# Queries and keys of the neighbourhood attention loaded with eight transfers of eight rows in place of four transfers of sixteen

## The chip, the cores and the metric

The kernel runs on one Trainium2 chip, as one program on 8 cores. A time is that of the slowest core in microseconds (us), from the start of the program to its end. All numbers in this part of the document come from the times of the kernel before and from one profiled execution of it, of which the slowest core, core 7, is shown.

## The reference, cut to what matters

The whole network is a neighbourhood attention on an image of 2 x 64 x 56 x 56, a triplet gate, an attention, a mixture of experts, another attention and another mixture of experts. The change lies in the first of them, which in the reference is:

```python
sh = _window_start(H, K)            # K = 7: the 7 x 7 window around each pixel, clipped at the edges
sw = _window_start(W, K)
ri = sh[:, None] + jnp.arange(K)[None, :]
ci = sw[:, None] + jnp.arange(K)[None, :]
kw = k[:, :, ri[:, :, None, None], ci[None, None, :, :], :]
vw = v[:, :, ri[:, :, None, None], ci[None, None, :, :], :]
attn = jnp.einsum('bnhwd,bnhiwjd->bnhwij', q, kw)
attn = attn + bias[None]
a = jax.nn.softmax(attn.reshape(B, NH, H, W, K * K), axis=-1)
out = jnp.einsum('bnhwij,bnhiwjd->bnhwd', a, vw)
```

There are B = 2 batches, 8 heads and 8 channels in a head; q, k and v come from one projection of the normalised input.

## The kernel before, in words

Every core computes the whole of the neighbourhood attention. A first step, `project_natten`, makes queries and keys on TensorE and stores them in HBM in the scratch tensor `scratch_na_qk`, each as two parts (`hi` and `lo`) whose sum is the value, so that a product of full precision can be taken in fast passes. It also makes the values and keeps them on the chip.

Then `natten` goes through 8 heads, 2 batches in each, and 28 tiles of 112 queries in each batch: 448 tiles, one after the other. For a tile TensorE multiplies the queries, `QS[b]`, with 280 keys of `KS[b]` around them (`scores`, L434), VectorE adds bias and mask and takes the least value (L543), ScalarE takes the exponential (L511), TensorE turns the result in three pieces (L445), ScalarE or VectorE copies it from PSUM (L499 and L494), and TensorE weighs the values with it (`weigh`, L463), for four tiles at a time, eight tiles behind the scores. GpSimd makes the bias tables of the next head from a gathered table (L418).

`QS[b]` and `KS[b]` have one buffer for each batch. Its first 32 partitions hold four copies of the head's eight rows, 3136 numbers (12,544 bytes) each: queries `hi, hi, lo, lo` against keys `hi, lo, hi, lo`, so that one matmul sums the four products. The loads are in SyncE's program (L400). For a head and a batch SyncE first waits until TensorE has weighed the last tile that used the buffer before (`weighed`); after that it issues four transfers of 16 rows each, queries and keys for two halves in turn. The transfers for batch 0 of a head are issued while batch 1 of the head before is being computed, and the other way round. TensorE waits for them ahead of the first score of a batch (`qk_loaded[b]`), 16 times in all. The gathered table of the head (`na_gathered`, L389), for which GpSimd waits, is issued by SyncE ahead of the loads for batch 0 of its head.

A transfer's source is written as `[[copies], [N, 8], [1, N]]`: the first dimension walks over two copies (step 0 for the queries, step `part` for the keys), the second over eight rows. Its target is a slice of 16 partitions.

Of the kernel before, what the change touches and what calls it, by code (L numbers as in the profile page):

```python
# [13 lines left out]
F32 = mybir.dt.float32  # L14
# [5 lines left out]
B, C, HH, WW = 2, 64, 56, 56  # L20
N = HH * WW
# [272 lines left out]
def natten(nc, core, wqk, wv, qk, rpb_pad, mask_in, w_proj, b_proj):  # L294
# [7 lines left out]
    hd = C // HEADS  # L302
# [4 lines left out]
    HEADS_PER = HEADS  # L307
# [15 lines left out]
    def place(s):  # L323

        return s // HT, s // NQT % B, s % NQT
    with ExitStack() as ctx:
        held = StageSemaphores(nc, ctx)

        def sem(what):
            return held(f"na_{what}")  # L330

        def sb(what, shape, dt=F32):
            return ctx.enter_context(nc.sbuf_tensor(f"na_{what}", shape, dt))
# [5 lines left out]
        QS, KS = ([sb(f"{w}{b}", [P, N], F32R) for b in range(B)] for w in ("QS", "KS"))  # L339
# [5 lines left out]
        qk_loaded = [sem(f"qk_loaded{b}") for b in range(B)]  # L345
# [20 lines left out]
        def by_dve(s):  # L366

            return s % (4 * SIDE) in (1, 4, 6, 9, 11, 13, 15)
# [3 lines left out]
        def wait_turned_copy(eng, i, s):  # L372


            mine = sum(by_dve(k) for k in range(s + 1))
            if by_dve(s):
                eng.wait_ge(t_copied_dve, DVE_TILES * i + mine)
            else:
                eng.wait_ge(t_copied_act, (NT - DVE_TILES) * i + s + 1 - mine)
        with nc.Block() as block:  # L380
            @block.sync
            def _(sp):
                sp.dma_start(mask[:], mask_in).then_inc(mask_loaded, 16)
                for i in range(PASSES):
                    for hp in range(HEADS_PER):
                        h = HEADS_PER * i + hp

                        sp.wait_ge(bias_ready, h + 1)
                        sp.dma_start(gathered[:].rearrange("p y x -> p (y x)"), bass.AP(rpb_pad.tensor, h * (BH * BW), [[BW, QY], [1, QX], [1, GY * BW]])  # L389
                                     ).then_inc(bias_loaded, 16)  # L390
                        for b in range(B):


                            sp.wait_ge(weighed, HT // SIDE * h + UG * (b + 1) + 1)
                            part, row = P * N, hd * N
                            for half in range(2):
                                at = slice(2 * hd * half, 2 * hd * (half + 1))

                                for dst, first, copies in ((QS, half * part, [0, 2]), (KS, C * N, [part, 2])):
                                    sp.dma_start(dst[b][at, :].bitcast(F32), bass.AP(  # L400
                                        qk.tensor, h * row + b * 2 * part + first, [copies, [N, hd], [1, N]])
                                    ).then_inc(qk_loaded[b], 16)

            @block.gpsimd
            def _(pool):
# [17 lines left out]
            @block.tensor  # L423
            def _(pe):
                def scores(i, s):
                    hp, b, t = place(s)
                    if t == 0:
                        pe.wait_ge(qk_loaded[b], 64 * (HEADS_PER * i + hp + 1))
                    if s >= BANKS:

                        pe.wait_ge(biased, NT * i + s - BANKS + 1)
                    ty, tx = divmod(t, TILES_X)
                    k = KS[b][:].rearrange("p (y x) -> p y x", x=WW)
                    pe.matmul(psS[0:QT, s % BANKS, 0:KT], QS[b][:, QT * t:QT * t + QT],  # L434
                              k[:, FIRST_Y[ty]:FIRST_Y[ty] + KY, FIRST_X[tx]:FIRST_X[tx] + KX],
                              start=True, stop=True).then_inc(s_ready, 1)

                def turn(i, s):
                    pe.wait_ge(exp_done, NT * i + s + 1)
                    if i == 0 and s == 0:  # L440
                        pe.wait_ge(idle_done, 1)
                    if s >= BANKS:
                        wait_turned_copy(pe, i, s - BANKS)
                    for n, r in enumerate(CHUNK_ROWS):
                        mm = pe.transpose(psT[0:KX * r, s % BANKS, QT * n:QT * n + QT],  # L445
                                          S[:, s % RING, VR * n:VR * n + KX * r], core.ident[0:QT, 0:QT])
                    mm.then_inc(t_ready, 1)

                def weigh(i, g):
                    f, k = half_of[g]  # L450
                    if k == 0 and f >= 1:

                        pe.wait_ge(o_taken, NH * i + f)
                    hp, b, t0 = place(SIDE * g)
                    tiles = range(SIDE * g, SIDE * g + SIDE)
                    for dve_copies in (True, False):
                        wait_turned_copy(pe, i, max(s for s in tiles if by_dve(s) == dve_copies))
                    for n, r in enumerate(CHUNK_ROWS):
                        for c in range(SIDE):
                            ty, tx = divmod(t0 + c, TILES_X)  # L460
                            v = V_BLOCKS.index((FIRST_Y[ty] + VY * n, FIRST_X[tx]))
                            first = HEADS * VN_NA * (B * v + b) + VN_NA * (HEADS_PER * i + hp)
                            mm = pe.matmul(psO[VT * c:VT * c + VT, QT * k:QT * k + QT], V_all[0:KX * r, first:first + VT],  # L463
                                           probT[0:KX * r, (SIDE * g + c) % T_RING, QT * n:QT * n + QT],
                                           start=(n == 0), stop=(n == len(CHUNK_ROWS) - 1), skip_group_check=True)
                    mm.then_inc(weighed, 1)

                def turn_outputs(i, f):
                    pe.wait_ge(o_taken, NH * i + f + 1)

                    pe.wait_ge(o_done, NH * i + f + 1)
                    for k in range(halves[f][1]):
                        mm = pe.transpose(psU[0:QT, P * k:P * k + P], OT[:, f % 2, QT * k:QT * k + QT], core.ident[:])
                    mm.then_inc(o_turned, 1)

                for i in range(PASSES):
                    for s in range(NT + WEIGH + 4):
                        if s < NT:
                            scores(i, s)
                        if TURN <= s < NT + TURN:  # L480
                            turn(i, s - TURN)
                        done = s - WEIGH + 1
                        if 0 < done <= NT and done % SIDE == 0:
                            weigh(i, done // SIDE - 1)
                        for f in range(NH):
                            if s == last_tile[f] + WEIGH + 3:
                                turn_outputs(i, f)
# [1630 lines left out]
```

## Time and profile before

| | us |
|---|---|
| median of 3 runs | 2803.38 |
| lowest and highest of them | 2713.22, 2858.24 |
| time of the profiled execution | 2698.62 |
| span of its slowest core, first to last instruction | 2696.8 |
| spans of the other cores | 2682.9 to 2696.2 |
| the tiles of the neighbourhood attention, first to last score | 110.8 to 509.6 |

The profile names a group of instructions by its line, engine, operation and tiles, with how many there are, how long they took, how long the engine sat idle ahead of them and what ended that idle time. SPq is the queue in which SyncE issues transfers: the time of such a row is that of issuing, not of moving the data. The granted clock of TensorE (PEclk) is 1.00 at 2.4 GHz and 0.50 at 1.2 GHz. DMA share is the busy part of the core's 16 DMA engines, and GB/s what they moved.

### The profile page before, as it was taken

The numbers are of one execution on the slowest core, as the hardware profiler recorded it, in microseconds if no ns is written. First come the engines' busy times: TensorE is split into PE (matmuls) and PEld (weight loads), VectorE is DVE, ScalarE is ACT, GpSimd is POOL, SyncE is SP. The second block draws the span as 40 slices with busy tenths as digits, with TensorE's granted clock in tenths as the row PEclk, the third lists the DMA queues.
The fourth block names the chain that finished last, engine by engine and source line by source line (L and its number), as shares of the span: only waits on it lengthen the run. The fifth ranks groups of instructions, "written<-read, shape, count | busy, mean of one in ns | idle before, by whom it ended". The sixth has DMA issues, their size and how long they took to land. (4 is left out here: it accounts for less than half of the span.)

```text
span 2696.8 us, 47108 instructions; the slowest of 8 cores (2682.9 to 2696.8 us)
## 1 busy us (share of the span) xinstructions
PE 2331.4 (86%) x16365; PEld 1367.1 (51%) x16365; DVE 1742.0 (65%) x4106; ACT 1483.5 (55%) x3217; POOL 877.1 (33%) x807
## 2 busy tenths in 40 slices
PE   3688888746999999999999999999676996999994
PEld 2577677534554554545455454545245555555542
DVE  4576676553877778787777877777134553888752
ACT  4377777512466666666666666666412552466661
POOL 1100110001566666666666666666400001100000
PEclk9798898855899999999999999999876895899995
DMA  4110110023001001010100101010113002000001
GB/s 149 52 42 37 44 38 36 14 36 65 4 12 43 17 12 49 12 48 13 45 18 12 48 12 48 12 43 18 49 53 65 1 1 59 4 18 14 15 19 26
DMA packets 97830, 87.59 MB, mean 32 GB/s; under 512 B 65176, under 2 KB 87674, under 8 KB 96034
## 3 DMA queue, kind: packets, MB, share of 16 engines
q1 hardware_dynamic: 97594, 84.59, 11.2%
q8 instruction: 131, 2.15, 0.3%
q14 instruction: 105, 0.86, 0.1%
HBM read 46.35 MB, written 26.63 MB: 27 GB/s over the span
## 5 line engine op out<-in xcount | busy, mean ns | idle before, releaser
L1432 ACT ACTIVATE a_prob<-a_psS 128x448 f32<-128x448 f32 (+1 forms) x1800 | 874.2, 536 | 556.6 <-PE a_psS L1340 545.0
L1462 DVE TENSOR_REDUCE a_part_max<-a_psM 128x1 f32<-128x448 f32 (+1 forms) x1600 | 1005.8, 674 | 261.3 <-PE a_psM L1325 254.7
L1233 POOL TENSOR_TENSOR a_sums<-a_prob 128x448 f32<-128x448 f32 x672 | 763.9, 1142 | 480.2 <-ACT a_prob L1432 476.5
L1340 PE MATMUL a_psS<-a_QS,a_KS 128*128 128x448 f32 (+1 forms) x1800 | 704.0, 404 | 14.4 <-DMA a_QS<-a_neg 9.0
L1325 PE MATMUL a_psM<-a_KS,a_QS 96*128 96x448 f32 (+1 forms) x1792 | 645.7, 390 | 21.2 <-DVE a_part_max L1462 14.8
L1340 PEld LDWEIGHTS a_psS<-a_QS,a_KS 128*128 128x128 f32 x1800 | 335.4, 189 | 453.3 <-ACT a_prob L1432 381.3
L1355 PE MATMUL a_psO<-a_prob,a_V 128*32 128x448 f32 (+1 forms) x3456 | 406.4, 542 | 0.0
L1325 PEld LDWEIGHTS a_psM<-a_KS,a_QS 96*128 96x128 f32 (+1 forms) x1792 | 337.2, 191 | 104.3 <-DVE a_part_max L1462 73.3
L511 ACT ACTIVATE na_S<-na_S,na_low 112x280 f32<-112x280 f32 x448 | 224.2, 524 | 122.3 <-DVE na_low L543 120.1
L434 PE MATMUL na_psS<-na_KS,na_QS 128*112 128x280 f32 x448 | 179.7, 403 | 70.3 <-DMA na_KS<-scratch_na_qk 70.1
L445 PE MATMUL na_psT<-ident,na_S 112*100 112x112 f32 (+1 forms) x1344 | 217.2, 277 | 10.8 <-ACT na_probT L499 8.8
L445 PEld LDWEIGHTS na_psT<-ident,na_S 112*100 112x100 f32 (+1 forms) x1344 | 154.4, 133 | 25.8 <-issue 13.0
L1366 PE MATMUL a_psD<-a_sums,a_ones 128*32 128x448 f32 x1344 | 161.1, 551 | 0.0
L964 POOL MEMSET m_Taug<- 1x3136 f32 (+1 forms) x2 | 3.4, 1724 | 399.0 <-POOLq L95 399.0
L434 PEld LDWEIGHTS na_psS<-na_KS,na_QS 128*112 128x112 f32 x448 | 85.8, 192 | 92.2 <-DMA na_KS<-scratch_na_qk 73.7
L1355 PEld LDWEIGHTS a_psO<-a_prob,a_V 128*32 128x32 f32 x3456 | 68.1, 108 | 120.6 <-issue 83.1
L543 DVE CUSTOM_DVE_ANT_0 na_S<-na_psS,T 112x280 f32<-112x280 f32 x224 | 96.5, 445 | 44.0 <-issue 42.9
L543 DVE CUSTOM_DVE_ANT_0 na_S<-na_psS,R 112x280 f32<-112x280 f32 x224 | 96.6, 445 | 40.7 <-issue 39.2
L1895 DVE TENSOR_TENSOR m_hidden<-m_gelu,m_pw 128x392 f32<-128x392 f32 x136 | 70.7, 560 | 65.4 <-PE m_pw L1784 54.5
L1455 DVE TENSOR_TENSOR a_KS<-a_psM,a_KS 32x448 fp32r<-32x448 f32 x112 | 67.8, 616 | 68.0 <-ACT a_KS L1410 67.2
L1831 ACT ACTIVATE m_gelu<-m_pu,m_b1s 128x392 f32<-128x392 f32 x136 | 73.3, 584 | 69.4 <-PE m_pu L1777 69.0
L1312 PE MATMUL a_psM<-a_Tk,a_parts 128*128 128x448 f32 x336 | 98.9, 389 | 12.5 <-PEq L95 10.9
(273 smaller groups left out, 2136.6 us busy)
## 6 DMA issues: line engine op xcount, KB each, us to landing
scratch_a_part<-a_O SPq DMA_DIRECT2D x56, 224.0 KB
a_sides<-scratch_a_part SPq DMA_DIRECT2D x8, 1568.0 KB, 8.2
scratch_na_qk<-np_parts SPq DMA_DIRECT2D x14, 448.0 KB, 2.6
na_QS<-scratch_na_qk SPq DMA_DIRECT2D x32, 196.0 KB
na_KS<-scratch_na_qk SPq DMA_DIRECT2D x32, 196.0 KB
scratch_a_den<-a_D SPq DMA_DIRECT2D x224, 1.8 KB
a_QS<-a_neg SPq DMA_DIRECT2D x200, 0.5 KB, 2.1
a_rec<-scratch_a_rec SPq DMA_DIRECT2D x8, 392.0 KB
```

Of the source, the lines that this page charges most:

```text
L434: pe.matmul(psS[0:QT, s % BANKS, 0:KT], QS[b][:, QT * t:QT * t + QT], k[:, FIRST_Y[ty]:FIRST_Y[ty] + KY, FIRST_X[tx]:FIRST_X[tx] + KX], st ...
L445: mm = pe.transpose(psT[0:KX * r, s % BANKS, QT * n:QT * n + QT], S[:, s % RING, VR * n:VR * n + KX * r], core.ident[0:QT, 0:QT])
L511: act.activation(S[:, s % RING, :], S[:, s % RING, :], ACT.Exp, scale=-1.0, bias=low[:, s % RING:s % RING + 1]).then_inc(exp_done, 1)
L543: dve.tensor_tensor_reduce(S[:, s % RING, :], psS[0:QT, s % BANKS, 0:KT], bias[hp % 2][:, place_of(*divmod(t, TILES_X)), :], 1.0, 3.0e38, ...
L1233: pool.tensor_tensor(sums[:, k % SUMS, :], prob[:, n % PROBS, :], prob[:, (n + 1) % PROBS, :], ALU.add).then_inc(paired, 1)
L1312: mm = pe.matmul(psM[:, bank + i, 0:wd], parts[:, u, int(x == "k"), half, :], src[:, wd * j:wd * (j + 1)], start=(half == 0), stop=(half = ...
L1325: mm = pe.matmul(psM[0:QC, bank + i, 0:KB], QS[u % 2][SPLIT_ROWS, QC * c:QC * (c + 1)], KS[u % 2][SPLIT_ROWS, KB * kb:KB * (kb + 1)], star ...
L1340: pe.matmul(psS[:, n % RING, 0:TB], KS[u % 2][:, P * c:P * (c + 1)], QS[u % 2][:, TB * s:TB * (s + 1)], start=True, stop=True).then_inc(s_ ...
L1355: mm = pe.matmul(psO[COL * i:COL * (i + 1), 0:TB], values(g, c), prob[:, (NCH * g + c) % PROBS, :], start=(r == 0), stop=False, skip_group ...
L1366: mm = pe.matmul(psD[COL * i:COL * (i + 1), 0:TB], ones[:], sums[:, (PAIRS * g + SIDES * r + i) % SUMS, :], start=(r == 0), stop=False, sk ...
L1432: act.activation(prob[:, n % PROBS, :], psS[:, n % RING, 0:TB], ACT.Exp, scale=scale).then_inc(exp_done, 1)
L1462: dve.tensor_reduce(part_max[0:QC, seg[0] % 2, at:at + len(pairs)], psM[0:QC, bank:bank + len(pairs), 0:KB], AX.X, ALU.max).then_inc(item_ ...
```

## The change

Each of the four transfers is split in two, one for each copy of the eight rows. The source has no dimension over copies any more, and the target is a slice of 8 partitions. Eight transfers are issued for a head and batch, in the order queries copy 0, queries copy 1, keys copy 0, keys copy 1, and then the same for the second half. The bytes, their places, the point of issue and the waits ahead of it stay. TensorE's wait counts eight transfers (128) in place of four (64).

```diff
-                                for dst, first, copies in ((QS, half * part, [0, 2]), (KS, C * N, [part, 2])):
-                                    sp.dma_start(dst[b][at, :].bitcast(F32), bass.AP(
-                                        qk.tensor, h * row + b * 2 * part + first, [copies, [N, hd], [1, N]])
-                                    ).then_inc(qk_loaded[b], 16)
+                                for dst, first, between in ((QS, half * part, 0), (KS, C * N, part)):
+                                    for copy in range(2):
+                                        sp.dma_start(dst[b][at.start + hd * copy:at.start + hd * (copy + 1), :].bitcast(F32), bass.AP(
+                                            qk.tensor, h * row + b * 2 * part + first + between * copy, [[N, hd], [1, N]])
+                                        ).then_inc(qk_loaded[b], 16)
...
-                        pe.wait_ge(qk_loaded[b], 64 * (HEADS_PER * i + hp + 1))
+                        pe.wait_ge(qk_loaded[b], 128 * (HEADS_PER * i + hp + 1))
```

## Rows read from the trace of the kernel before

**Rows 1.** Spans of the cores: us, mean granted clock; the slowest

```profile
core 7: 2696.8 us, clock 0.897
```

**Rows 2.** The page's 40 slices of the span: busy tenths, granted clock in tenths

```profile
PE   3688888746999999999999999999676996999994
...
PEclk9798898855899999999999999999876895899995
```

**Rows 3.** The page's costliest groups: busy, mean ns, idle before, releaser; the scores

```profile
L434 PE MATMUL na_psS<-na_KS,na_QS 128*112 128x280 f32 x448 | 179.7, 403 | 70.3 <-DMA na_KS<-scratch_na_qk 70.1
```

**Rows 4.** Waits from 130 to 512 us: total, times, longest us

```profile
PE na_psS L434 <- DMA na_KS<-scratch_na_qk: 44.6, 14, 4.1
```

**Rows 5.** Timeline of TensorE, first two batches: start, us, what, [idle before]

```profile
110.78 1.04 PE L434 MATMUL na_psS<-na_KS,na_QS 128*112 128x280 f32 x3 [25.41 <-DMA na_KS<-scratch_na_qk]
...
129.27 0.37 PE L434 MATMUL na_psS<-na_KS,na_QS 128*112 128x280 f32 x1
...
130.83 0.39 PE L434 MATMUL na_psS<-na_KS,na_QS 128*112 128x280 f32 x1
```

**Rows 6.** Timeline of SyncE's queue: start, us, line, what is issued

```profile
86.63 0.35 SPq L383 DMA_DIRECT2D na_mask<-in_mask  x1
87.03 0.82 SPq L389 DMA_DIRECT2D na_gathered<-in_rpb  x1
87.90 1.46 SPq L400 DMA_DIRECT2D na_QS<-scratch_na_qk  x1
...
93.25 0.59 SPq L400 DMA_DIRECT2D na_KS<-scratch_na_qk  x1
...
136.62 0.60 SPq L400 DMA_DIRECT2D na_QS<-scratch_na_qk  x1
...
138.53 0.59 SPq L400 DMA_DIRECT2D na_KS<-scratch_na_qk  x1
...
165.02 0.71 SPq L389 DMA_DIRECT2D na_gathered<-in_rpb  x1
```

**Rows 7.** Timeline of TensorE around the load of the third batch

```profile
150.36 0.37 PE L434 MATMUL na_psS<-na_KS,na_QS 128*112 128x280 f32 x1
...
155.18 0.49 PE L434 MATMUL na_psS<-na_KS,na_QS 128*112 128x280 f32 x1 [3.45 <-DMA na_KS<-scratch_na_qk]
155.47 0.76 PE L445 MATMUL na_psT<-ident,na_S 112*100 112x112 f32 x3
```

**Rows 8.** Busy time in stretches in which one kind of transfer is under way

```profile
core 7: us, PE busy (x) PEld busy (x) DVE busy (x) ACT busy (x) POOL busy (x), PEclk, DMA share, GB/s
...
93.10:94.60 1.50, 0.00 (x0) 0.00 (x0) 0.00 (x0) 0.00 (x0) 0.00 (x0) 0.50 0.51 193
...
140.00:154.00 14.00, 11.23 (x164) 9.14 (x161) 9.85 (x57) 11.08 (x27) 0.00 (x0) 1.00 0.13 53
...
24.50:31.50 7.00, 0.00 (x0) 0.00 (x0) 0.00 (x0) 0.00 (x0) 0.00 (x0) 1.00 0.94 199
...
608.60:611.40 2.80, 0.00 (x0) 0.00 (x0) 0.00 (x0) 0.00 (x0) 0.00 (x0) 0.50 1.02 249
...
864.00:869.50 5.50, 5.50 (x37) 2.58 (x36) 4.86 (x10) 3.45 (x8) 3.28 (x3) 1.00 0.89 294
```

**Rows 9.** The same view, stretches from first score to first score of a batch

```profile
130.83:155.18 24.35, 20.13 (x291) 16.65 (x287) 17.16 (x100) 19.26 (x47) 3.14 (x5) 1.00 0.09 35
155.18:180.67 25.49, 21.55 (x288) 18.02 (x288) 17.56 (x100) 18.89 (x46) 0.00 (x0) 0.93 0.13 46
180.67:205.49 24.82, 20.30 (x288) 16.66 (x288) 17.48 (x100) 18.79 (x46) 6.34 (x9) 1.00 0.09 36
...
155.18:488.76 333.58, 283.41 (x3731) 236.62 (x3732) 228.78 (x1303) 245.57 (x595) 38.04 (x54) 0.91 0.10 40
```

**Rows 10.** Timeline of GpSimd ahead of the first tiles

```profile
95.42 6.26 POOL L418 TENSOR_TENSOR R<-na_mask,na_gathered 112x280 f32<-112x280 f32 x9 [54.72 <-DMA na_gathered<-in_rpb]
```

**Rows 11.** Timeline of VectorE ahead of the first tiles

```profile
111.49 0.06 DVE L542 MEMSET na_idle<- 112x1 f32 x1 [23.12 <-PE na_psS L434]
```

## The prediction, written before the changed kernel was run

> **What bounds the kernel now.** I read the spans first. The slowest core needs 2696.8 us [rows 1] and the others lie within 14 us of it; all run the same program here, so core 7 stands for them. The slices of the span [rows 2] say where TensorE isn't full: slices 3 to 7, 67 us each and all within the neighbourhood attention, show it 8 tenths busy, while slices 11 to 28 all show 9. The costliest groups give the reason by name: ahead of the scores TensorE sat idle for 70.3 us, 70.1 of them until the keys had been loaded [rows 3]. The list of waits splits this. From 130 to 512 us there are 14 waits of 44.6 us in total [rows 4], so 3.19 us each, and the first wait, 25.4 us [rows 5], comes before. There are 16 loads: the second one, issued with the first, is on time [rows 5] (a score at 130.83 with no idle time ahead of it).
>
> How one load goes is seen in the two timelines. SyncE issues the four transfers of the third batch from 136.62 to 139.12 us [rows 6]; TensorE starts its scores at 155.18 [rows 7]. So a load takes 18.6 us from the first issue to the first score. It moves 4 x 196 KB, 802,816 bytes. While it is under way the DMA share is 0.13 and the rate 53 GB/s [rows 8] (140 to 154 us): 0.13 of 16 engines are two engines, at 26.5 GB/s each. At 53 GB/s the bytes take 15.1 us; the other 3.4 us are issue, start and the way back of the semaphore.
>
> What would TensorE do without the wait? In the second batch, which waits for nothing, first score to last score is 130.83 to 150.36, 19.5 us; the step from last score to next first score, when the data are there, is 129.27 to 130.83, 1.56 us (a turn of outputs and a weighing lie between) [rows 5, 7]. That is 21.1 us for 28 tiles. So the third batch could have begun at 130.83 + 21.1 = 151.9, which is 15.3 us after the first issue. **A load has 15.3 us and takes 18.6**; the wait follows.
>
> A stall costs a second time. After it the granted clock is 0.50 for a while: the first transposes after 155.18 take 0.76 us [rows 7], and the stretch from 155.18 to 180.67 has a mean clock of 0.93, where the two stretches beside it have 1.00 [rows 9]. Thirteen batches from 155.18 to 488.76 take 333.58 us [rows 9], 25.66 each. Less the mean wait of 3.19 that is 22.47. A batch at full clock takes 24.82 - 3.5 = 21.3 (the stretch from 180.67 to 205.49 with its wait of 3.5), or the 21.1 above; with 21.2 the clock costs 1.26 us a batch.
>
> **The change, part by part.** *The dimension over copies goes.* The load before has a source whose outermost dimension has 2 steps and runs on 2 engines. The gathered table has a source whose outermost dimension has 8 steps and a target of 112 partitions. While it is under way the share is 0.51 and the rate 193 GB/s [rows 8] (93.1 to 94.6): 8 engines at 24 GB/s. So the number of engines follows the outermost dimension of the access pattern, and not the partitions of the target (112 would have given 14 or 16 engines). After the change the outermost dimension has 8 steps on both sides: 8 engines, one row of 12,544 bytes each per transfer. The Trainium skill (DMA: Bandwidth & Descriptors, "Why a DMA increments its semaphore by 16 and not by 1") states this as a rule: the largest number up to 16 that divides the slowest dimension of both patterns. The trace agrees, with 2 engines and 8.
>
> *What eight engines give.* The upper bound of the rate is that of the gathered table, 193 GB/s: 4.2 us of data, which the issue of eight transfers, 8 x 0.63 = 5.1 us (0.63 from 136.62 to 138.53 in three steps [rows 6]), would hide. The lower bound is the rate before, 53 GB/s, if something on the side of the target binds. There are rows that say so: the copy into 64 partitions of `Taug` has 0.94 of 16 engines busy but moves only 199 GB/s, 13.2 for each busy engine [rows 8] (24.5 to 31.5), where a load into 128 partitions (`a_sides`) gets 294 GB/s at a share of 0.89, 20.6 each [rows 8] (864 to 869.5), and the load before 26.5 each. Engines that write to the same partitions' neighbourhood share a rate. Eight engines on eight adjacent rows share more than those do. But two loads from HBM in a row into different 64 partitions (`tg_g3b`) reach 249 GB/s, 15.3 for each busy engine [rows 8] (608.6 to 611.4), which is 1.25 times the 199. Where engines are not in step, one that is ahead writes to other partitions already.
>
> What is needed is little. No wait is left when the data take at most 15.3 - 3.4 = 11.9 us, a rate of 67 GB/s, 1.27 times the rate before. I take an estimate of 75 GB/s, 1.4 times the 53: above the 1.25 of those rows, since here four engines or more and not two would share a rate and can spread over four groups of rows (0 to 31 in steps of 8) in the queue. It gives 10.7 us. **So the wait goes: 44.6 us**, and with it the slow clock of 14 batches, 14 x 1.26 = 17.6 us. Together 62 us. What is late next is TensorE itself: at 21.2 us a batch it is busy 20.1 to 20.3 us at full clock and ScalarE 19.3 at most [rows 9], so nothing can go far below that. That a full TensorE keeps its clock is seen in slices 12 to 28 [rows 2].
>
> *The first load.* It is issued from 87.90 behind mask and gathered table [rows 6], and the table still moves until 94.6 [rows 8]. The first score is at 110.78 [rows 5], 16.2 us later. With 10.7 us of data in place of 15.1 it comes 4.4 us sooner. The least gain is 0; the most is 9.8 us, for VectorE can't begin before GpSimd has made the bias at 95.42 + 6.26 = 101.68 [rows 10], and it began at 111.49 [rows 11]. I take 4.
>
> *Twice the transfers to issue.* Four more at 0.63 us are 2.5 us of SyncE a load. SyncE otherwise waits for `weighed`. The bytes of the last transfer are issued 5.1 us after the first, far within 10.7 us of data: nothing. At the full rate of 193 GB/s the issue would bind, at 5.1 us, still under 11.9. Behind the eight transfers in the queue stands the gathered table. It would be issued at 167.5 in place of 165.02 [rows 6], and GpSimd, which waits for it, needs 6.3 us for a batch of bias that is used at 205.49 [rows 9]; with the shorter batches some 30 us remain. Nothing. TensorE's wait changes its number only.
>
> The sum is 44.6 + 17.6 + 4 = 66 us. On the profiled execution's own time, 2698.62 (span 2696.8 and 1.8 around it), that gives 2632. That execution is 104.8 us faster than the median of the runs shown, 2803.38, and 14.6 faster than the lowest; the forecast is given on the scale of the median, 2803.4 - 66 = 2737, and the low end of the range on that of the lowest.
>
> **The rivals.** *Eight engines on two lanes.* If four adjacent partitions have one way in of 26.5 GB/s, the rate that one engine reached alone, a transfer into eight partitions gets two of them, 53 GB/s, however many engines work at it; and the engines take the transfers in the same order, so all stand at the same door. Then a load takes the 15.1 us that it took, and at the 24.9 GB/s a lane that the shared copy shows (199 over eight lanes) 16.1 us, 1.0 more. The time is then the same, up to 14 x 1.0 = 14 us more, and the profile shows a share of 0.5 with 50 GB/s: 2803 to 2817. For it: the 199 GB/s row. Against it: the engines start one after the other, and one that gets ahead leaves the rest of the lane to others. The Trainium skill (SBUF — State Buffer, "Door 1: The DMA port swizzle") gives such a map: four adjacent partitions share a port, and 0 to 63 cover eight ports. Its 27.2 GB/s a port would make 54 GB/s of two, or 14.8 us, an estimate from that page; the trace agrees with it for 64 partitions, and no row here shows eight. Chance 0.25.
>
> *Part of the wait stays.* If the engines spread only a little, at 53 to 67 GB/s, the wait shrinks from 3.2 us towards none; at 60 GB/s the data take 13.4 us, 1.5 us of wait stay, and 14 x 1.7 = 24 us plus some of the 17.6 for the clock and 1.7 of the first load are won, 26 to 43 us: 2760 to 2777. Chance 0.12.
>
> *Full rate.* At 193 GB/s the wait goes as in the forecast and the first load gives 9.8 in place of 4: 72 us, 2731. It can't be told from the forecast by the time; both have 0.55 together.
>
> *One engine for eight partitions.* If engines are given out by partitions of the target, eight each, the 16 partitions before had two engines and eight partitions get one. All 64 rows then pass one engine at 26.5 GB/s: 30.3 us, 15.1 more, at each of 14 loads, and at the first: 15 x 15.1 = 227 us, 3030. It decides as soon as fewer than two engines work. Against it: the gathered table has 112 partitions and 8 engines, not 14. A loss of over 2% by contention alone needs 3.9 us more a load, 19 us of data or 42 GB/s, less than any row. Chance of both together 0.08.
>
> **How the numbers follow.** A measurement of this kernel tells about 2%, 56 us, from no change. Faster by more than that: the forecast and the full rate, 0.55, and the best of the partial case, 0.01. Slower by more than 2%: 0.08. The rest, 0.36, is within 2%. The range reaches from the lowest run less the full gain, 2713 - 74 = 2639 (72 and 2 for the pitch of 21.1), to the lanes' case from the median, 2803 + 12 = 2815 (most of its 14). That leaves out 0.08 for the slow rival and some 0.1 at both ends. For the likeliest case alone the range is 2639 to 2745.
>
> **What would show it.** Each step has its row in the profile after. Share of the DMA engines during a load: 0.5 shows eight engines, 0.06 one. Rate in the same stretch: over 67 GB/s and the waits of L434 for the keys are gone but for the first; at 50 to 54 with a share of 0.5 the lanes bind and 14 waits of 3 to 4 us are left. The granted clock from 155 us on should be 1.00 throughout, and first score to first score 21.2 us. The first score should come near 106 us, and the last near 443 in place of 509.6. The prediction is wrong if the engines stay in step on two lanes, or if TensorE's clock falls within the attention with no stall ahead of it.

## The result, and the profile after

| | before, us | after, us |
|---|---|---|
| median of 10 runs each | 2714.63 | 2642.69 |
| lowest | 2701.8 | 2636.82 |
| ratio after to before, 95% interval | | 0.9753 (0.9733 to 0.9772) |
| slowest span of the profiled execution | 2696.8 | 2643.3 |
| first score, mean of the 8 cores | 110.4 | 106.0 |
| first to last score, mean of the 8 cores | 397.9 | 342.4 |
| last score to the end, mean of the 8 cores | 2183.2 | 2186.4 |

The changed kernel is faster by 2.47%; of 2714.63 us that is 67. The ratio is taken from undisturbed runs of both kernels; executions with one die at a lower clock, which both kernels have and which lift the two medians (by their times, 2803.38 and 2858.24 of the three that stood ahead of the prediction are such), are left out of it. The three lower rows come from the times of the first and the last instruction of L434 (L435 after) on each core. They say where the time was won: 4.4 us ahead of the first score, 55.5 within the tiles, and nothing after them. The first of these is rough, as the time of the first score differs from core to core by more (107.5 to 115.7 us before). Counted from SyncE's first issue of queries and keys to the first score it is 22.3 us before and 17.5 after, so 4.8 us are won there. The slowest core of the profiled execution is now core 4.

The slices show it from afar: TensorE has 9 tenths in slices 3 to 6, where 8 stood [rows 2]. This is the page of the changed kernel, with the group of the scores from its list of the costliest:

```profile
PE   3699998368999999999999999999586996999994
...
PEclk9799999556999999999999999999775995899995
...
L435 PE MATMUL na_psS<-na_KS,na_QS 128*112 128x280 f32 x448 | 171.2, 384 | 23.7 <-DMA na_KS<-scratch_na_qk 20.3
```

Of the 70.1 us of waiting for the keys [rows 3], 20.3 are left, and all of them are the first wait. The waits of TensorE from 120 to 445 us (total, times, longest) no longer hold a DMA. Two new entries stand there, put down to no releaser:

```profile
PE na_psT L446 <- ACT na_probT L500: 12.3, 54, 0.4
PE na_psS L435 <- issue: 3.1, 1, 3.1
PE na_psT L446 <- issue: 2.7, 1, 2.7
```

The load of the third batch in SyncE's queue; each row is two transfers:

```profile
131.44 0.61 SPq L401 DMA_DIRECT2D na_QS<-scratch_na_qk  x2
132.09 0.63 SPq L401 DMA_DIRECT2D na_KS<-scratch_na_qk  x2
132.77 0.63 SPq L401 DMA_DIRECT2D na_QS<-scratch_na_qk  x2
133.44 0.63 SPq L401 DMA_DIRECT2D na_KS<-scratch_na_qk  x2
```

Eight transfers are issued in 2.6 us, as long as the four before took [rows 6]: 0.33 us each against 0.63. Other loads take longer to issue: over the 14 of all eight cores the median is 3.5 us, 0.44 each. And TensorE at its first score of all and at the start of that batch:

```profile
106.00 1.04 PE L435 MATMUL na_psS<-na_KS,na_QS 128*112 128x280 f32 x3 [20.34 <-DMA na_KS<-scratch_na_qk]
...
145.18 0.37 PE L435 MATMUL na_psS<-na_KS,na_QS 128*112 128x280 f32 x1
145.39 0.45 PE L446 MATMUL na_psT<-ident,na_S 112*100 112x112 f32 x3
145.78 0.79 PE L464 MATMUL na_psO<-na_probT,na_V_all 100*32 100x112 f32 x24
146.49 0.39 PE L435 MATMUL na_psS<-na_KS,na_QS 128*112 128x280 f32 x1
```

The first score comes at 106.00 in place of 110.78 [rows 5]. The score at 146.49 follows with no idle time where 3.45 us stood before [rows 7]. The busy times by stretch (columns as in [rows 8]): the third batch, the fourth, the fifth, thirteen batches together, and 10 us of the load of the third batch:

```profile
146.49:167.94 21.45, 20.15 (x292) 16.70 (x288) 17.40 (x100) 18.76 (x47) 2.26 (x4) 1.00 0.27 57
167.94:194.20 26.26, 22.80 (x292) 18.92 (x288) 17.84 (x100) 19.39 (x47) 4.10 (x6) 0.87 0.21 32
...
146.49:431.81 285.32, 266.51 (x3736) 220.14 (x3732) 228.07 (x1303) 244.56 (x596) 38.10 (x54) 0.98 0.27 46
...
132.50:142.50 10.00, 9.48 (x135) 7.91 (x138) 8.16 (x49) 8.84 (x22) 0.00 (x0) 1.00 0.48 73
```

While a load is under way 0.48 of 16 engines are busy, eight, and they move 73 GB/s, 9.5 for each. Before it was two engines and 53 GB/s [rows 8]. At 73 GB/s the 802,816 bytes take 11.0 us. That is one stretch; over the 14 loads of all eight cores the time from the first packet of a load to the end of its last has a median of 10.7 us, where it was 16.3 before. Thirteen batches take 285.3 us, 21.95 each, against 25.66 [rows 9], and the granted clock is 0.98 against 0.91. The fourth batch (26.26 us at 0.87) is one of the two that hold a new wait; the other is the twelfth (320.79 to 347.20, 26.4 us). The remaining eleven take 20.8 to 21.5. A new wait of 3 us so costs a batch 5 us.

### The profile page after: what moved, and what is told of

It is laid out like the page before. It is cut to its first block and busy times, and to the rows that moved or that the text cites. A ratio compares the mean times of both kernels' runs of the same rounds, so it can differ in the third digit from the quotient of the medians.

```text
span 2643.3 us, 47172 instructions; the slowest of 8 cores (2622.1 to 2643.3 us)
## 1 busy us (share of the span) xinstructions
PE 2317.6 (88%) x16365; PEld 1352.0 (51%) x16365; DVE 1743.2 (66%) x4106; ACT 1481.7 (56%) x3217; POOL 877.6 (33%) x807
## 5 line engine op out<-in xcount | busy, mean ns | idle before, releaser
L1356 PE MATMUL a_psO<-a_prob,a_V 128*32 128x448 f32 (+1 forms) x3456 | 406.3, 542 | 0.0
L446 PE MATMUL na_psT<-ident,na_S 112*100 112x112 f32 (+1 forms) x1344 | 203.8, 264 | 18.2 <-ACT na_probT L500 13.0
L435 PE MATMUL na_psS<-na_KS,na_QS 128*112 128x280 f32 x448 | 171.2, 384 | 23.7 <-DMA na_KS<-scratch_na_qk 20.3
L446 PEld LDWEIGHTS na_psT<-ident,na_S 112*100 112x100 f32 (+1 forms) x1344 | 143.6, 127 | 34.1 <-ACT na_S L512 17.4
L544 DVE CUSTOM_DVE_ANT_0 na_S<-na_psS,R 112x280 f32<-112x280 f32 x224 | 96.2, 445 | 22.3 <-issue 21.6
L500 ACT ACTIVATE na_probT<-na_psT 100x336 f32<-100x336 f32 x252 | 109.5, 434 | 0.6 <-PE na_psT L446 0.6
```

The costliest lines, as they stand in the source:

```text
L500: return act.activation(out, in_, ACT.Copy)
L544: dve.tensor_tensor_reduce(S[:, s % RING, :], psS[0:QT, s % BANKS, 0:KT], bias[hp % 2][:, place_of(*divmod(t, TILES_X)), :], 1.0, 3.0e38, ...
L1356: mm = pe.matmul(psO[COL * i:COL * (i + 1), 0:TB], values(g, c), prob[:, (NCH * g + c) % PROBS, :], start=(r == 0), stop=False, skip_group ...
```

## The experiments

Each ratio is to the kernel before, measured on the same chip in turn with it, with its 95% interval. Four questions were to be settled: whether the number of engines or the number of transfers counts, whether a shared way into neighbouring partitions sets the 73 GB/s, whether the end of the wait is all of the gain, and what the new waits are.

**Eight transfers on two engines (e1_cols).** The kernel before with each transfer cut in columns:

```diff
-                                    sp.dma_start(dst[b][at, :].bitcast(F32), bass.AP(
-                                        qk.tensor, h * row + b * 2 * part + first, [copies, [N, hd], [1, N]])
-                                    ).then_inc(qk_loaded[b], 16)
+                                    for n in (0, N // 2):
+                                        sp.dma_start(dst[b][at, n:n + N // 2].bitcast(F32), bass.AP(
+                                            qk.tensor, h * row + b * 2 * part + first + n, [copies, [N, hd], [1, N // 2]])
+                                        ).then_inc(qk_loaded[b], 16)
```

> Eight transfers a load as in the changed kernel, but each is half the columns of sixteen rows, with the dimension of two copies still outermost. If the number of engines is what counts: two engines again (DMA share 0.13, 53 GB/s), 14 waits of about 3.2 us, the time of the kernel before within 0.5% (ratio 0.995 to 1.005). Rival, that eight smaller transfers do it whatever engines they run on: no waits, ratio 0.975 as the changed kernel.

Measured: 1.0013 (0.9997 to 1.0030). A stretch of one load, and the waits of TensorE from 120 to 520 us:

```profile
138.00:152.00 14.00, 12.10 (x188) 9.85 (x180) 10.07 (x59) 11.97 (x30) 0.00 (x0) 1.00 0.14 54
```

```profile
PE na_psS L435 <- DMA na_KS<-scratch_na_qk: 49.7, 14, 4.6
```

Two engines, 54 GB/s, 14 waits, as expected. Eight transfers of half the size gain nothing; the engines do it. In the profile the waits are even 5.1 us longer in total than before [rows 4], with eight transfers that take 5.0 us to issue.

**Another order of the eight (e2_pair).** The changed kernel with the loop over copies outside the one over queries and keys, so that two transfers in a row go into the same eight partitions:

```diff
-                                for dst, first, between in ((QS, half * part, 0), (KS, C * N, part)):
-                                    for copy in range(2):
+                                for copy in range(2):
+                                    for dst, first, between in ((QS, half * part, 0), (KS, C * N, part)):
```

> The changed kernel with another order of its eight transfers: queries and keys of one copy next to each other, so that two transfers in a row go into the same eight partitions. If four adjacent partitions share one way in of 26.5 GB/s and the 75 GB/s come from engines that run ahead into other partitions: they can get ahead less, the data take 13 to 14.5 us in place of 10.7 (55 to 62 GB/s), over the 11.9 us that are free, waits of 1 to 2.5 us come back at most batches, ratio 0.98 to 0.99. Rival, that the rate is that of eight engines on this source whatever the target: 75 GB/s, no waits, ratio 0.975.

Measured: 0.9764 (0.9736 to 0.9792). One load:

```profile
141.00:152.00 11.00, 10.51 (x159) 8.78 (x157) 8.96 (x53) 9.85 (x25) 0.00 (x0) 1.00 0.50 60
```

The rate fell with nothing changed but the order: 60 GB/s with the same eight engines. It isn't a matter of this stretch: over the 14 loads of all eight cores a load's packets take 12.7 us (median), against 10.7 in the changed kernel. So the target matters, and the engines do not stand in step: that would have given 53 in either order. The waits hardly came back, though: 2 for the keys, 1.0 us together, and the ratio isn't told from that of the changed kernel. The last packet of a load ends 13.6 us after the first issue (median), and a TensorE that waits for nothing comes 15.0 us after it, so the load is still about in time; the 11.9 us that the prediction allowed for the data were too strict. The expectation was right on the rate and wrong on the time.

**The rows four partitions apart (e3_lanes, e3b_lanes).** Row r of copy c on partition 4r + c, for queries and keys alike, so that the products summed are the same:

```diff
-                                        sp.dma_start(dst[b][at.start + hd * copy:at.start + hd * (copy + 1), :].bitcast(F32), bass.AP(
+                                        sp.dma_start(dst[b][2 * half + copy:4 * hd:4, :].bitcast(F32), bass.AP(
```

> The changed kernel with the eight rows of a copy four partitions apart (row r of copy c on partition 4r + c), queries and keys alike. If four adjacent partitions share one way in: each of the eight engines has its own, 160 to 200 GB/s while data move, a load in 4 to 5 us. The waits are gone already, so the time gains only on the first load (first score at 101 to 103 us in place of 106) and where instruction fetches stand behind slow packets: ratio 0.970 to 0.974. Rival, that the rate is that of eight engines on this source whatever the target: 75 GB/s as in the changed kernel, first score at 106, ratio 0.975.

> The version with the rows four partitions apart again, for a direct comparison: ratio 0.969 to 0.973, some 10 us below the changed kernel, of which 5 to 6 from the first load and the rest from waits without releaser that are gone (none over 1 us).

Measured: 0.9708 (0.9692 to 0.9723), and again 0.9733 (0.9717 to 0.9748) beside the changed kernel on the same chip. The first load and a later one:

```profile
96.00:103.00 7.00, 1.04 (x3) 0.68 (x3) 0.15 (x2) 0.00 (x0) 6.27 (x9) 0.50 0.51 212
130.00:135.00 5.00, 4.76 (x77) 4.07 (x73) 4.07 (x26) 4.34 (x12) 0.00 (x0) 1.00 0.37 122
```

In the first stretch, where transfers stand in line, the same eight engines move 212 GB/s, 26.5 each, the full rate of an engine. That rules out that source or engines set the 73. In the second the share is only 0.37: there the issue sets the pace. It takes 5.1 us, against 2.6 to 3.5 in the changed kernel, for a target of strided partitions, and a load's packets take 6.4 us (median) where 4 to 5 had been expected:

```profile
127.58 1.27 SPq L401 DMA_DIRECT2D na_QS<-scratch_na_qk  x2
...
131.48 1.25 SPq L401 DMA_DIRECT2D na_KS<-scratch_na_qk  x2
```

**Four transfers, rows outermost (e4_rows).** The kernel before with two dimensions of the source in another order and nothing else; the copies of a row come to lie on neighbouring partitions:

```diff
-                                        qk.tensor, h * row + b * 2 * part + first, [copies, [N, hd], [1, N]])
+                                        qk.tensor, h * row + b * 2 * part + first, [[N, hd], copies, [1, N]])
```

> The kernel before with its four transfers of sixteen rows and nothing else but the order of the source's dimensions: eight rows outermost, two copies inside, so that the copies of a row lie on neighbouring partitions (16 half + 2 r + copy). If the engines follow the outermost dimension and four adjacent partitions share one way in: eight engines on four ways, up to 106 GB/s, 7.6 to 9 us of data, no waits for keys, first score at 102 to 105 us, and instruction fetches held up for less long than in the changed kernel: ratio 0.971 to 0.975. Rival, that it takes the eight transfers of one copy: two engines, 53 GB/s, ratio 0.995 to 1.005.

Measured: 0.9749 (0.9734 to 0.9764). The first loads and a later one:

```profile
93.00:106.00 13.00, 5.03 (x24) 4.41 (x25) 4.07 (x27) 3.84 (x9) 6.26 (x9) 0.52 0.51 111
128.00:135.00 7.00, 6.51 (x106) 5.31 (x108) 5.85 (x35) 6.35 (x16) 0.00 (x0) 1.00 0.47 106
```

Eight engines and 106 GB/s into 16 adjacent partitions, which is 4 x 26.5. With the 212 for eight rows four apart (8 x 26.5) that is one way of 26.5 GB/s for four adjacent partitions. The Trainium skill (SBUF — State Buffer, "Door 1: The DMA port swizzle") has both: four adjacent partitions on a port, and 104 GB/s for partitions 0 to 15. The trace agrees, with 106. The expectation held in each point, and the four transfers of the kernel before could stay.

**Half the bytes on two engines (e5_half).** The kernel before, with only the first half of the columns loaded for heads 1 to 7:

```diff
+                                    n = N if h == 0 else N // 2
...
-                                        qk.tensor, h * row + b * 2 * part + first, [copies, [N, hd], [1, N]])
+                                        qk.tensor, h * row + b * 2 * part + first, [copies, [N, hd], [1, n]])
```

> The kernel before, with only the first half of the columns loaded for heads 1 to 7 (the second half keeps the data of head 0, so the output is not the reference's). Two engines at 53 GB/s, 7.5 us of data, under the 11.9 us that are free. If the gain of the change is that a load ends in time: no waits from 130 us on, granted clock 1.00, 21.2 us from first score to first score, and all of the gain but that of the first load, ratio 0.975 to 0.979. Rival, that part of the gain comes from something else in the changed transfers: ratio 0.98 or more.

Measured: 0.9747 (0.9731 to 0.9762). Thirteen batches:

```profile
157.14:432.80 275.66, 262.29 (x3736) 216.31 (x3732) 227.43 (x1303) 244.25 (x596) 38.16 (x54) 1.00 0.09 29
```

No waits for keys, a clock of 1.00, 21.2 us a batch. With two engines as before and only the bytes halved the same gain is there as soon as a load ends in time. That shows that wait and clock are all of the gain within the tiles; the first load is unchanged here, and from its issue to the first score it takes 22.6 us, against 22.3 in the kernel before.

**The changed kernel again (e0_after), and loads for head 0 alone (e6_once).** In the second, heads 1 to 7 compute on head 0's data:

```diff
-                            for half in range(2):
+                            for half in range(2 if h == 0 else 0):
...
-                        pe.wait_ge(qk_loaded[b], 128 * (HEADS_PER * i + hp + 1))
+                        pe.wait_ge(qk_loaded[b], 128)
```

> The changed kernel again, beside the next ones: ratio 0.973 to 0.977, first score at 106 to 107 us, one or two waits of 3 to 4 us in the middle of a batch, put down to no releaser, on most cores.

> The changed kernel with queries and keys loaded for head 0 alone (heads 1 to 7 compute on head 0's data, so the output is not the reference's): what is left when no load can delay anything from 127 us on. If the waits in mid-batch are instruction fetches that stand behind a load's packets, none over 1 us is left, and the last score comes 21.2 us a batch after the first, some 5 us below the changed kernel: ratio 0.971 to 0.974. Rival, that those waits come from the stream of instructions itself, whatever moves beside it: they stay, ratio 0.975.

Measured: e0_after 0.9757 (0.9741 to 0.9772), e6_once 0.9755 (0.9738 to 0.9773). The longest wait of VectorE put down to no releaser, from 120 us to the last tiles: first the changed kernel in its own profile, then e0_after, then e6_once (e3_lanes and e4_rows have 0.9 too):

```profile
DVE na_S L544 <- issue: 49.5, 88, 4.1
```

```profile
DVE na_idle L543 <- issue: 8.1, 8, 2.3
```

```profile
DVE na_S L544 <- issue: 43.2, 80, 0.9
```

The means over eight cores, as in the first table, put all of it side by side:

| | first score | first to last score | last score at |
|---|---|---|---|
| before | 110.4 | 397.9 | 508.3 |
| e1_cols | 110.1 | 406.3 | 516.4 |
| e2_pair | 108.5 | 347.8 | 456.3 |
| changed kernel | 106.0 | 342.4 | 448.4 |
| e5_half | 111.8 | 336.3 | 448.1 |
| e0_after | 104.0 | 338.6 | 442.6 |
| e6_once | 104.8 | 336.2 | 441.0 |
| e4_rows | 103.2 | 336.2 | 439.4 |
| e3b_lanes | 100.7 | 338.0 | 438.7 |

What follows. Without a load after the first there are 336.2 us from first to last score, and e4_rows and e5_half are there too. e3b_lanes stands at 338.0: its first score comes 2.7 us before GpSimd has made the bias, and TensorE then waits for VectorE. The changed kernel lies 2.4 to 6.2 us above the 336.2, differently from one execution to the next, and e2_pair, with slower loads, 11.6. So the new waits come with slow loads on eight engines and go when loads are fast or use two engines.

What is late there can be read from the traces. The instructions themselves reach the core in DMA packets of a kind of their own, `instruction`, in the queues q8 and q14. In e6_once the packets of q8 start at the same places in the run of the 448 tiles on every core, give or take two tiles, which says when each one is due in the other kernels. On core 4 of the changed kernel the one due at 332.4 us starts at 340.04, 7.6 us late and 1.2 us behind the end of a load, whose packets run from 328.0 to 338.8. TensorE and VectorE go on until 339.5 and 338.9, then stand still and start again at 342.56 and 343.01. The packets that start from 328 to 339.5 us (number, MB, share of 16 engines), and from 339.5 to 342:

```profile
q1 hardware_dynamic: 150, 0.85, 50.6%
```

```profile
q1 hardware_dynamic: 90, 0.26, 31.3%
q8 instruction: 1, 0.02, 2.6%
q14 instruction: 1, 0.01, 0.8%
```

And TensorE behind them:

```profile
342.56 0.41 PE L435 MATMUL na_psS<-na_KS,na_QS 128*112 128x280 f32 x1 [3.08 <-issue]
```

All eight cores have this wait, with the packet 6.3 to 7.7 us late. Four have the one in the fourth batch too, with a packet 5.5 to 6.1 us late, and on the four without it that packet is at most 3.3 us late. In e0_after other packets are late (6.3 to 7.0 us on all eight cores for one of them), and the waits are there; in e2_pair they are up to 9.5 us late and the waits last up to 6.1 us. In e4_rows none is over 5.2 us late, in e3_lanes and e3b_lanes none over 3.9, with two engines (before, e1_cols, e5_half) none over 2.9 and in e6_once none over 1.8. Of these, e4_rows, e3_lanes, e3b_lanes, e5_half and e6_once have no wait over 1.2 us without a releaser, and before and e1_cols none over 1.7 but those of VectorE that go with TensorE's wait for the keys. The packet is late while both engines still run, so their wait doesn't make it late. Two things stay open: some packets are over 6 us late without a wait over 1.4 us behind them, so how much lateness is harmless isn't known; and that a packet stands behind those of the load on one of the eight busy engines is inferred, for the trace doesn't name the engine of a packet.

The expectation for e0_after, waits of 3 to 4 us on most cores, was too high (1.3 to 2.4), and the one for e6_once missed: its profile has no waits left, as expected, but its ratio isn't below that of the changed kernel. What a few us in this part are worth is at the edge of what a ratio can tell here, and the parts behind it differ by as much (from last score to end 2172 to 2197 us on single cores, over all kernels).

The fastest version is that of e3_lanes and e3b_lanes: 2631.85 us against 2638.96 for the changed kernel on the same chip, medians of 6 and 4 runs, 7 us or 0.27%, where some 10 had been expected. The difference is small: the interval of e3b_lanes (0.9717 to 0.9748) overlaps that of e0_after a little; that of e3_lanes (0.9692 to 0.9723) lies below it, but was taken on another chip.

## Why the prediction was right or wrong

**The number on record failed in one step**: "the forecast is given on the scale of the median, 2803.4 - 66 = 2737". Measured are 2642.69 us, 94 below it. The term that was mis-sized is the 2803.4: it was the median of three runs of which two stood 90 us and more above the third, and over ten runs the kernel before has a median of 2714.63, 89 below. The gain itself, 66 us, was measured as 67. Set against the 2714.63, the forecast of 2737 would even be a loss; 2714.63 - 66 = 2649 would have been 6 us from the measured time. The profiled execution, 2698.62, and the lowest of the three, 2713.22, stood much nearer to the ten runs. The prediction had both numbers (2632 on the scale of the profile) and chose the wrong one; the measured median lies inside the range by 3.7 us only, near its low end, which had been taken from the lowest run.

**What bounds the kernel: right.** A load had 15.3 us and took 18.6 on core 7; over all cores and loads the kernel before has a median of 18.2 us from first issue to first score, and the kernels without the wait 15.0. With half the bytes on the same two engines (e5_half) all 14 waits go.

**Eight engines: right.** The share is 0.48, and e1_cols shows that the outermost dimension does it and not the number or size of the transfers. That rules out the rival of one engine for eight partitions.

**75 GB/s between 53 and 193: right, and by the reason given; that the size fits so well is in part luck.** Measured are 73. No row gave the 75: it was chosen between 67 and 193, a little above a ratio of 1.25 seen elsewhere. Little hung on it, as e2_pair shows, which has almost all of the gain at 60. The two-lane rival was right about the ways in (e3_lanes, e4_rows) and wrong about the engines in step: the order of the transfers moves the rate from 73 to 60. The Trainium skill (SBUF — State Buffer, "Can I just issue two DMAs to hit both halves?") says that the ports follow from the partitions of a single transfer, and that two transfers can't be fused to reach more of them. The trace differs: here eight transfers in line, each into eight partitions, reach 73 GB/s, more than the 53 of two ways, and for such transfers the measurement decides.

**The wait goes, 44.6 us, and the clock with it, 17.6: right in kind, up to 6 us too high in the changed kernel.** The two terms together are 62 us; without any load the tiles take 397.9 - 336.2 = 61.7 us less (e6_once). The changed kernel's profile has 55.5, the second one 59.3. The rest is in the new waits, behind late instruction packets, and in the low clock behind them. The prediction had no such term: it named a clock that falls with no stall ahead of it as a risk, and the stall that came was another.

**The first load, 4 us: right.** From the first issue to the first score 4.8 us are won in the profile and 5.4 in e0_after.

**Issue at 0.63 us each: wrong.** A transfer of the changed kernel takes 0.33 in the load shown, 0.44 in the median of all. It cost nothing here either way, since the issue was hidden behind the data in both sums.

**11.9 us free for the data: too small**, and with it the case in which part of the wait stays. It put 1.5 us of wait at each load for 60 GB/s and 26 to 43 us of gain; e2_pair moves 60 GB/s, has two waits of 1.0 us together on its slowest core and a ratio of 0.9764. The 3.4 us for issue, start and semaphore were mis-sized. In the kernel before the first packet starts 1.4 us after the first issue, the packets take 16.3 us and not 15.1, and the score comes 0.5 us behind the last of them: 1.9 us and not 3.4 are outside the data. In e2_pair it is 0.9 us ahead of them, and its 12.7 us of packets fit into the 15.0.

## What to carry to other kernels

Read the share of the DMA engines while a transfer is under way, not only its size: 0.13 was two engines out of 16, because a dimension of two copies stood outermost. Put the long dimension outermost (here even without more transfers, e4_rows), and lay the rows so that the engines that work at the same time write to different groups of four partitions. A wait of 3 us costs more than itself where TensorE's clock falls behind it: here 1.26 us more each; and it is gone as soon as the load ends in time, so a faster load than that buys little. What it can still buy are the waits behind instruction packets that come late beside a long load on many engines, 2.4 to 6.2 us here.

## What the runs showed of the hardware that was not expected

Issuing a transfer from SyncE costs by its pattern: 0.33 to 0.44 us for eight contiguous rows into adjacent partitions, 0.63 to 0.7 where the source has one dimension more (before, e1_cols, e4_rows), and 0.64 where the target's partitions are four apart, 5.1 us for eight of them.

Eight engines queued on two ways of 26.5 GB/s are not held to 53: they reached 73 in one order of the transfers and 60 in another. Engines that get ahead and write elsewhere explain both; the order of the transfers is all that was varied to test it.

Instructions arrive in DMA packets too. Beside loads that keep eight engines busy for 11 us, instruction packets start up to 7.7 us late, and VectorE and TensorE stand still for up to 4.3 us, in two places of an execution; with 7.7 us of load (e4_rows, 106 GB/s) or less, or with loads on two engines, they are late by 5.2 us at most and no such wait is there.
